# Nine of the thirteen 1,000-row tables by one-hot matmuls instead of seven, in chunks of 128 rows, with two one-hot buffers

## The chip, the cores and the metric

The kernel runs on one core of one Trainium2 chip. The metric is the device time of one execution in microseconds (us), of which three runs are shown for the kernel before. Its engines are named as the profile names them: PE is TensorE (PEld its weight loads), DVE is VectorE, ACT is ScalarE, POOL is GpSimd, SP is SyncE, whose queue carries only DMA issues here.

## The reference

A recommendation model: 2048 samples, 26 embedding tables of 128 columns, a dense feature vector of 128, all products between pairs of the 27 vectors of a sample, and three dense layers.

```python
e = stack([tbl_f[ids[:, f]] for f in range(26)], axis=1)      # 2048 x 26 x 128
sd = einsum('bfd,bd->bf', e, dense)                             # 26 products with the dense vector
ss = einsum('bfd,bgd->bfg', e, e)                               # all pairs; the 325 above the diagonal
z = concatenate([dense, sd, ss[:, iu, ju]], axis=1)
h = maximum(concatenate([z, dense], axis=1) @ W_top1 + b_top1, 0)   # 607 -> 512
h = maximum(h @ W_top2 + b_top2, 0)                              # 512 -> 256
y = h @ W_top3                                                   # 256 -> 1
```

Thirteen of the 26 tables have 1,000 rows, four 1,250, eight 12,500 and one 125,000. All numbers are float32.

## The kernel before

The 2048 samples go in 8 groups of 256 (`GROUP`), a group in 2 tiles of 128 samples (`TILES`). Each of POOL, PE, ACT and DVE runs its own program, a hardware loop (`Fori`) whose body holds two groups, h = 0 and 1; PE, ACT and DVE run three turns of it and then the last two groups written out. The order on each engine is written by hand; semaphores join them.

**Gathered tables.** For 19 tables (`GATHERED`) POOL issues one indirect DMA per tile and table (L350), 38 a group, into `E`, which holds four tiles, so two groups. Gathers of one tile come in five runs (`TRUNS`, four slots each, the dense vector being slot 0). Ahead of tile 0 of the second group POOL waits for `w1_ready` and `w2_ready` (L346), since the raw weights lie in the last two tiles of `E` until DVE has made their residuals. SP loads the indices of a group (L294) when PE has transposed the last unit of the group two earlier.

**Picked tables.** Seven of the 1,000-row tables (`PICKED`, `NX`) stay in SBUF, split in a rounded part and a residual (`table_hi`, `table_lo`). A table is 8 chunks (`VC`) of 125 rows (`VP`). For each table and group DVE compares the ids with the row numbers of each chunk, 8 instructions on 256 columns, into one of three buffers of `onehot` (`RING`; `make_onehot`, L683). PE multiplies: `pick(k)` is 16 matmuls of 256 columns, hi and lo of 8 chunks, into half of a bank (L367). ACT copies two picks at once into `ET` (`copy_picked`, L549).

**The order of a group on PE** (`group`, L415): Gram matmuls of 6 of the 16 units (`AHEAD`); the transposes of tile 1's gathered rows in five units, banks E0, E1, H0, H1, E0 (L394); the other 10 Gram units; `fill("G")`; 12 matmuls of the first layer on the dense vector (L430); `fill("L1X")`; 13 transposes of the Gram blocks, stage GT (L441); `fill("GT")`; two units of transposes of Z, stage ZT (L454); `fill("ZT")`; 36 matmuls of the first layer (L466, L472); `fill("L1")`; 24 matmuls of the second (L488, L494); `fill("L2")`; the last layer (L504). A fill holds the picks of the *next* group, by the table `FILL`, and in stages L1 and L2 the transposes of the next group's tile 0.

**ACT** copies Gram blocks (L574), the transposed rows of three of five units (L539), the dot products (L588, `copy_dots`), and makes the rounded parts (L583, L593, L597, L610) and half of the ReLUs (L605, L614). ACT's `fill` copies a pair of picks in the stage in which its second pick stands. **DVE** makes the one-hots: `MIDDLE` of them at the group's start, up to `LATE` after the dense residual (L707), the others after the residuals of Z (L718, L723). After these come the residuals of the hidden layer (`h1_lo`, L734), two ReLUs (L740) and its row copies (L696). A one-hot waits until PE has used its buffer (L679, L681).

**Start.** SP loads each raw table in two pieces into one of three buffers (`STAGE`, L316) and the ids of the picked tables to all partitions (L308). ACT rounds each table (L640), DVE makes one-hot and residual (L683, L769), PE picks and transposes by `PROLOGUE_T`. Then DVE makes the weights' residuals (L781 to L786), and the first group begins.

Of the kernel before, what the change touches and what calls it, by code (L numbers as in the profile page):

```python
# [33 lines left out]
P = 128  # L34
BATCH = 2048
D = 128
NF = 26
# [6 lines left out]
ROWS = NJ * SLOTS - 1  # L44
VOCAB = [1000, 1000, 12500, 1250, 125000, 1250, 1250, 1000, 12500, 1000, 12500, 1000, 12500,
         1000, 1000, 12500, 1000, 12500, 1000, 1000, 12500, 1250, 12500, 1000, 1000, 1000]
NX = 7
SMALL = 1000
VC = 8
VP = SMALL // VC  # L50
PICKED = [f for f in range(NF) if VOCAB[f] == SMALL][:NX]
GATHERED = [f for f in range(NF) if f not in PICKED]
NG = len(GATHERED)
# [18 lines left out]
       NMAIN[0] + NP * (s % 2) + runs(range(REST[s % 2][0], s, 2)) for s in range(NF)]  # L72
H1, H2 = 512, 256
M1, M2 = H1 // P, H2 // P
RING = 3
STAGE = 3
HALF = (NX + 1) // 2

# [5 lines left out]
GTUNITS = [list(range(s, min(s + 8, NF), 2)) for s in range(0, NF, 8)]  # L84
PICK_UNITS = [list(range(k, min(k + 2, NX))) for k in range(0, NX, 2)]

FILL = {"G": [0], "L1X": [], "GT": [1, 2], "ZT": [3, 4], "L1": [5], "L2": [6]}

NT = len(TRUNS)
T_FILL = {"L1": range(NT // 2), "L2": range(NT // 2, NT)}  # L90

PROLOGUE_T = [range(0), range(0), range(0, 2), range(2, 3), range(3, 4), range(4, NT), range(0)]
LATE = 5
MIDDLE = 2


# [32 lines left out]
def build(nc, dense, idx, rows, gathered_tables, picked_tables, w1p, w1a, w1b, b1, w2, b2, w3,  # L129
          ident_in, vid_in, y):  # L130
    with ExitStack() as ctx:  # L131
        def sb(name, shape, dt=F32):
            return ctx.enter_context(nc.sbuf_tensor(name, shape, dt))

        def sem(name):
            return ctx.enter_context(nc.semaphore(name))

        idx_sb = [sb(f"idx{h}", [P, TILES, NG], U32) for h in (0, 1)]
        dense_sb = [sb(f"dense{h}", [P, TILES, D]) for h in (0, 1)]
        rows_sb = [sb(f"rows{q}", [P, n, GROUP], I32) for q, n in enumerate((HALF, NX - HALF))]  # L140
        E = sb("E", [P, 2 * TILES, NG, D])
# [3 lines left out]
        raw = shared[:, 0:STAGE * VC * D].rearrange("p (n m) -> p n m", n=STAGE)  # L145
        G = shared[0:ROWS, 0:NF * NP].rearrange("q (f p) -> q f p", p=NP)
        Z = shared[:, NF * NP:NF * NP + NJ * ZCOLS].rearrange("p (j m) -> p j m", j=NJ)
        y_row = shared[0:1, NF * NP + NJ * ZCOLS:NF * NP + NJ * ZCOLS + 2 * GROUP].rearrange("a (h s) -> a h s", h=2)
        table_hi = sb("table_hi", [P, NX, VC * D], F32R)
        table_lo = sb("table_lo", [P, NX, VC * D], F32R)  # L150
        onehot = sb("onehot", [P, RING, VC, GROUP], F32R)
        zT_hi = sb("zT_hi", [P, len(CHUNK), GROUP], F32R)
# [38 lines left out]
        raw_loaded = [sem(f"raw_loaded{n}") for n in range(STAGE)]  # L191
# [53 lines left out]
        def picked(i, h, k):  # L245

            return i * (2 * NX) + (h * NX + k + 1)
# [35 lines left out]
        def group_no(i, h):  # L283
            return i * 2 + h
# [5 lines left out]
        @block.sync  # L290
        def _(sync):
            def load_gather_inputs(i, h):
                g = group_no(i, h)
                sync.dma_start(idx_sb[h][:, :, :],  # L294
                               idx[bass.ds(g * TILES, TILES), :, :].rearrange("t p f -> p t f")
                               ).then_inc(idx_loaded[h], 16)
                sync.dma_start(dense_sb[h][:, :, :],
                               dense[bass.ds(g * TILES, TILES), :, :].rearrange("t p d -> p t d")
                               ).then_inc(dense_loaded[h], 16)

            def load_rows(i, h, first=False):
                for q in (0, 1):
                    tables = range(q * HALF, min((q + 1) * HALF, NX))
                    if not first:

                        sync.wait_ge(onehot_ready, picked(i, h - 1, tables[-1]))
                    src = rows[:, tables[0]:tables[-1] + 1, bass.ds(group_no(i, h) * GROUP, GROUP)]
                    sync.dma_start(rows_sb[q][:, 0:len(tables), :], src.to_broadcast([P, len(tables), GROUP])  # L308
                                   ).then_inc(rows_loaded[q], 16)

            def load_raw(n):
                if n >= STAGE:
                    sync.wait_ge(lo_ready, n - STAGE + 1)
                src = picked_tables[n].rearrange("(p c) d -> p (c d)", c=VC)
                for a, b in ((0, 112), (112, VP)):
                    sync.dma_start(raw[a:b, n % STAGE, :], src[a:b, :]).then_inc(raw_loaded[n % STAGE], 16)  # L316

            load_gather_inputs(0, 0)
            load_raw(0)
            load_rows(0, 0, first=True)  # L320
            load_raw(1)
            load_raw(2)
            load_gather_inputs(0, 1)
            for n in range(3, NX):
                load_raw(n)
            load_rows(0, 1)
            with sync.Fori(1, NGROUP // 2) as i:
                for h in (0, 1):

                    wait_full(sync, ("T", len(TUNITS) - 1), i - 1, h)  # L330
                    load_gather_inputs(i, h)
                    load_rows(i, h)
            for h in (0, 1):
                sync.wait_ge(y_stored[h], NGROUP // 2 * 16 + 1)
# [23 lines left out]
        def _(pe):  # L358
            def pick(k, i, h, first=False):
# [5 lines left out]
                for c in range(VC):  # L365
                    for part in (table_hi, table_lo):
                        last = nc.tensor.matmul(  # L367
                            bank[BANK[use]][:, (k % 2) * GROUP:(k % 2 + 1) * GROUP],
                            part[0:VP, k, c * D:(c + 1) * D], onehot[0:VP, k % RING, c, :],
                            start=(c == 0 and part is table_hi), stop=(c == VC - 1 and part is table_lo))  # L370
                last.then_inc(onehot_used, 1)

            def fill(stage, i, h, more):

                if more:
                    transpose_rows(T_FILL.get(stage, ()), i, h + 1)
                    for k in FILL[stage]:
                        pick(k, i, h + 1)
# [136 lines left out]
            for k in range(NX):  # L515
                pe.wait_ge(lo_ready, k + 1)
                pick(k, 0, 0, first=(k // 2 < 2))
                if k == 0:
                    pe.wait_ge(consts_loaded, 16 * 2)
                transpose_rows(PROLOGUE_T[k], 0, 0)  # L520
            with pe.Fori(0, NGROUP // 2 - 1) as i:
# [7 lines left out]
        def _(act):  # L529
# [23 lines left out]
            def fill(stage, i, h, more):  # L553

                if more:
                    copy_rows(T_FILL.get(stage, ()), i, h + 1)
                    for unit, ks in enumerate(PICK_UNITS):
                        if ks[-1] in FILL[stage]:
                            copy_picked(unit, i, h + 1)
# [76 lines left out]
            act.dma_start(w3_sb[:, :], w3).then_inc(weights_loaded, 16)  # L636

            for n in range(NX):
                act.wait_ge(raw_loaded[n % STAGE], 32 * (n // STAGE + 1))
                nc.scalar.activation(table_hi[0:VP, n, :], raw[0:VP, n % STAGE, :], ACT.Copy).then_inc(hi_ready, 1)  # L640
                if n == 1:
                    act.dma_start(w1p_raw[:, :, :], w1p.rearrange("(c p) m -> p c m", p=P)).then_inc(w1_loaded, 16)
                    act.dma_start(w1a_raw, w1a).then_inc(w1_loaded, 16)
                    act.dma_start(w1b_raw, w1b).then_inc(w1_loaded, 16)
                    act.dma_start(w2_raw, w2.rearrange("(c p) m -> p c m", p=P)).then_inc(w2_loaded, 16)
                if n == NX - 2:

                    act.wait_ge(w1_loaded, 16 * 3)
                    nc.scalar.activation(w1p_hi[:, :, :], w1p_raw[:, :, :], ACT.Copy).then_inc(w1_hi_ready, 1)

                for unit, ks in enumerate(PICK_UNITS):
                    if ks[-1] == n - 1:
                        copy_picked(unit, 0, 0)
                if n > 0:
                    copy_rows(PROLOGUE_T[n - 1], 0, 0)
            copy_picked(len(PICK_UNITS) - 1, 0, 0)
            copy_rows(PROLOGUE_T[NX - 1], 0, 0)
            act.wait_ge(w1d_sum, 1)
# [11 lines left out]
        def _(dve):  # L670
            def make_onehot(k, i, h, first=False):
# [5 lines left out]

                if k >= RING:
                    dve.wait_ge(onehot_used, picked(i, h, k - RING))  # L679
                elif not first:  # L680
                    dve.wait_ge(onehot_used, picked(i, h - 1, range(k, NX, RING)[-1]))  # L681
                for c in range(VC):
                    last = nc.vector.tensor_scalar(onehot[0:VP, k % RING, c, :], rows_sb[q][0:VP, k % HALF, :],  # L683
                                                   vid[0:VP, c:c + 1], None, op0=ALU.is_equal)
                last.then_inc(onehot_ready, 1)
# [14 lines left out]
            def group(i, h, more=True):  # L700
# [10 lines left out]
                if more:  # L711
                    for k in range(MIDDLE, LATE):
                        make_onehot(k, i, h + 1)
# [13 lines left out]
                if more:  # L727
                    for k in range(LATE, NX):
                        make_onehot(k, i, h + 1)
# [35 lines left out]
            for n in range(NX):  # L765
                make_onehot(n, 0, 0, first=True)

                dve.wait_ge(hi_ready, n + 1)
                nc.vector.tensor_tensor(table_lo[0:VP, n, :], raw[0:VP, n % STAGE, :],  # L769
                                        table_hi[0:VP, n, :].bitcast(F32), op=ALU.subtract).then_inc(lo_ready, 1)  # L770
                if n > 0:
                    copy_rows(PROLOGUE_T[n - 1], 0, 0)
            copy_rows(PROLOGUE_T[NX - 1], 0, 0)

# [70 lines left out]
```

## Time and profile before

| what | value |
|---|---|
| three runs | 422.33 us median (418.8 to 423.1) |
| profiled execution, its span from first to last instruction | 423.7 us |
| PE matmuls | 355.1 us busy, 84% |
| PE weight loads | 343.4 us, 81% |
| POOL | 296.9 us, 70% |
| ACT | 276.4 us, 65% |
| DVE | 232.0 us, 55% |
| DMA | 34.34 MB, mean 81 GB/s |
| mean granted clock of PE | 0.952 |

The profile is of one execution, whose span is 423.7 us; the profile gives no other time of it. Busy time is the time in which an engine runs at least one instruction; PE's matmuls are pipelined, so that its pace is read from the starts of its instructions rather than from its busy time. An idle time is put down to what released the engine last; "issue" means that the profile shows nothing that was waited for. The granted clock is given as a share of 2.4 GHz.

### The profile page before, as it was taken

What the parts mean: (1) busy time and instruction counts of PE and PEld (TensorE: products, weight loads), DVE (VectorE), ACT (ScalarE), POOL (GpSimd) and SP (SyncE); (2) the same over time, 40 slices, a digit from 0 to 9 for tenths busy, and PEclk for the clock granted to TensorE, in tenths of its full rate; (3) what the DMA queues carried; (4) which work ended last, traced back from release to release, by engine and by line L of the source; (5) the groups of instructions that cost most, each with busy time, mean ns of one, the idle gap of its engine ahead of it and who ended that gap; (6) DMA issues with size and microseconds to landing.
All of it is one profiled execution on the core that took longest, in us unless ns stands there. A gap on an engine that the chain in (4) does not pass through costs nothing.

```text
span 423.7 us, 8988 instructions
## 1 busy us (share of the span) xinstructions
PE 355.1 (84%) x3002; PEld 343.4 (81%) x3002; DVE 232.0 (55%) x589; ACT 276.4 (65%) x881; POOL 296.9 (70%) x308
## 2 busy tenths in 40 slices
PE   0367769997999869997999869997899969999777
PEld 0367769896989769896989769896899959898766
DVE  0589962666367642667258633667247634562132
ACT  2045857667884667767875577767675667848762
POOL 5777777777777777777777777777777777777000
PEclk9988969999999969999999989999899989999879
DMA  5699322651232222632225322422223522121000
GB/s 120 171 266 280 98 72 51 106 88 52 71 99 64 83 65 56 100 87 56 65 76 86 81 65 56 100 87 56 65 68 90 84 52 57 50 57 51 13 2 0
DMA packets 24565, 34.34 MB, mean 81 GB/s; under 512 B 8291, under 2 KB 18155, under 8 KB 24534
## 3 DMA queue, kind: packets, MB, share of 16 engines
q0 software_dynamic: 9728, 19.94, 17.5%
q1 hardware_dynamic: 12854, 12.13, 14.8%
q10 hardware_dynamic: 1952, 1.92, 1.8%
q8 instruction: 12, 0.20, 0.2%
q14 instruction: 19, 0.16, 0.1%
HBM read 33.96 MB, written 0.01 MB: 80 GB/s over the span
## 4 chain that ended last, share of the span: by engine, by line
POOL 69%; issue 23%; PE 4%; ACT 3%; DMA 1%; POOLq 0%; DVE 0%
POOL E L350 69%; ACT shared L574 1%; PE bank_H L466 1%; ACT shared L588 1%; PE bank_T L409 1%; DMA E<-in_tbl,idx 1%; PE bank_H L472 0%; DMA idx<-in_idx 0%; PE bank_G L409 0%; PE bank_T L454 0%; POOLq L131 0%; PE bank_H L510 0%; DVE shared L740 0%; PE bank_H L488 0%; PE bank_E L394 0%
## 5 line engine op out<-in xcount | busy, mean ns | idle before, releaser
L350 POOL DMA_INDIRECT E<-in_tbl,idx x304 | 296.7, 976 | 95.5 <-issue 92.3
L683 DVE TENSOR_SCALAR onehot<-rows,vid 125x256 fp32r<-125x256 int32 x448 | 140.7, 386 | 72.8 <-PE bank_E L367 61.7
L367 PE MATMUL bank_E<-onehot,table_hi 125*128 125x256 f32 x448 | 116.4, 297 | 25.0 <-DVE table_lo L769 21.4
L367 PE MATMUL bank_E<-onehot,table_lo 125*128 125x256 f32 x448 | 112.6, 289 | 0.0
L367 PEld LDWEIGHTS bank_E<-onehot,table_hi 125*128 125x128 f32 x448 | 88.5, 197 | 26.2 <-DVE table_lo L769 22.4
L367 PEld LDWEIGHTS bank_E<-onehot,table_lo 125*128 125x128 f32 x448 | 88.6, 198 | 0.0
L574 ACT ACTIVATE shared<-bank_T 107x104 f32<-107x104 f32 (+3 forms) x256 | 72.9, 355 | 14.0 <-PE bank_T L409 7.1
L574 ACT ACTIVATE shared<-bank_G 26x104 f32<-26x104 f32 (+3 forms) x256 | 74.2, 357 | 3.0 <-PE bank_G L409 2.5
L409 PEld LDWEIGHTS bank_T<-ET 128*107 128x107 f32 x512 | 55.4, 187 | 10.1 <-ACT ET L549 4.5
L409 PE MATMUL bank_T<-ET 128*107 128x104 f32 x512 | 58.8, 272 | 5.7 <-ACT shared L574 3.2
L409 PE MATMUL bank_G<-ET 128*107 128x104 f32 x512 | 60.1, 276 | 0.0
L409 PEld LDWEIGHTS bank_G<-ET 128*107 128x107 f32 x512 | 57.4, 192 | 0.0
L549 ACT ACTIVATE ET<-bank_E 128x512 f32<-128x512 f32 (+1 forms) x32 | 32.5, 1016 | 11.6 <-PE bank_E L367 11.0
L588 ACT ACTIVATE shared<-bank_T 64x104 f32<-64x104 f32 (+7 forms) x120 | 27.7, 231 | 17.2 <-PE bank_T L441 15.8
L394 PE MATMUL bank_E<-ident,E 128*128 128x128 f32 x88 | 14.0, 297 | 26.4 <-DMA E<-in_tbl,idx 26.4
L394 PEld LDWEIGHTS bank_E<-ident,E 128*128 128x128 f32 x88 | 10.6, 151 | 28.3 <-issue 21.5
L539 ACT ACTIVATE ET<-bank_E 128x512 f32<-128x512 f32 x16 | 17.8, 1113 | 19.5 <-PE bank_E L394 19.5
L466 PE MATMUL bank_H<-zT_hi,w1p_hi 126*128 126x256 f32 (+2 forms) x96 | 24.8, 293 | 0.0
L466 PE MATMUL bank_H<-zT_hi,w1p_lo 126*128 126x256 f32 (+2 forms) x96 | 24.5, 290 | 0.0
L707 DVE TENSOR_TENSOR xT_lo<-ET,xT_hi 128x256 fp32r<-128x256 f32 x8 | 5.0, 629 | 34.4 <-ACT xT_hi L583 34.4
L605 ACT ACTIVATE shared<-bank_H,b_sb 128x256 f32<-128x256 f32 x16 | 6.7, 471 | 23.3 <-PE bank_H L472 23.3
L640 ACT ACTIVATE table_hi<-shared 125x1024 fp32r<-125x1024 f32 x7 | 7.4, 1054 | 21.0 <-DMA shared<-in_tbl 21.0
(79 smaller groups left out, 479.4 us busy)
## 6 DMA issues: line engine op xcount, KB each, us to landing
E<-in_tbl,idx POOLq DMA_INDIRECT x304, 2.5
rows<-in_rows SPq DMA_DIRECT2D x8, 512.0 KB
shared<-in_tbl SPq DMA_DIRECT2D x7, 448.0 KB
rows<-in_rows SPq DMA_DIRECT2D x8, 384.0 KB
dense<-in_dense SPq DMA_DIRECT2D x8, 128.0 KB, 2.6
E<-in_w1p ACTq DMA_DIRECT2D x1, 768.0 KB, 13.0
E<-in_w ACTq DMA_DIRECT2D x1, 512.0 KB, 22.5
shared<-in_tbl SPq DMA_DIRECT2D x7, 52.0 KB
```

Of the source, the lines that this page charges most:

```text
L350: pool.indirect_dma_start(out=E[:, h * TILES + t, table, :], out_offset=None, in_=gathered_tables[table], in_offset=bass.IndirectOffsetOnA ...
L367: last = nc.tensor.matmul(bank[BANK[use]][:, (k % 2) * GROUP:(k % 2 + 1) * GROUP], part[0:VP, k, c * D:(c + 1) * D], onehot[0:VP, k % RING ...
L394: last = nc.tensor.transpose(bank[b][:, k * P:(k + 1) * P], src, ident[:, :])
L409: last = nc.tensor.matmul(bank[b][0:ROWS, k * NJ * NF:(k + 1) * NJ * NF].rearrange("m (j f) -> m j f", j=NJ), ET[:, p, :, :].rearrange("d ...
L466: nc.tensor.matmul(l1_out(m), w[0:n, c, m * P:(m + 1) * P], zT_hi[0:n, c, :], start=False, stop=False)
L539: nc.scalar.activation(et_slots(t, s, n), bank[b][:, 0:n * P].rearrange("d (f j q) -> d f j q", f=n, j=NJ), ACT.Copy).then_inc(bank_empty[ ...
L549: nc.scalar.activation(ET[:, :, :, s:s + n].rearrange("d p j f -> d f j p"), bank[b][:, 0:n * GROUP].rearrange("d (f j p) -> d f j p", f=n ...
L574: nc.scalar.activation(G[0:rows, :, 4 * u:4 * u + 4].rearrange("m f k -> m k f"), src[:, :, j, :], ACT.Copy).then_inc(block_copied if j el ...
L588: copy_dots(act, lambda out, in_: nc.scalar.activation(out, in_, ACT.Copy), dot_units(0, more), i, h)
L605: last = nc.scalar.activation(h1T[:, m, :], l1_out(m), ACT.Relu, bias=b1_sb[:, m:m + 1])
L640: nc.scalar.activation(table_hi[0:VP, n, :], raw[0:VP, n % STAGE, :], ACT.Copy).then_inc(hi_ready, 1)
L683: last = nc.vector.tensor_scalar(onehot[0:VP, k % RING, c, :], rows_sb[q][0:VP, k % HALF, :], vid[0:VP, c:c + 1], None, op0=ALU.is_equal)
```

## The change

Two more tables are picked (`NX` 9), two fewer gathered (17). A chunk has 128 rows: the host pads a picked table with 24 zero rows to 1,024, and a raw table is loaded by one DMA. `onehot` has two buffers. The fills, `PROLOGUE_T` and `LATE` are set anew for nine picks; ids of picked tables are now loaded five and four tables at a time (`HALF` is 5). The space reserved in SBUF for the descriptors of POOL's DMAs goes from the default 16,384 to 8,192 bytes a partition.

```diff
-NX = 7
+NX = 9
 SMALL = 1000
 VC = 8
-VP = SMALL // VC
+VP = P
...
-RING = 3
+RING = 2
...
-FILL = {"G": [0], "L1X": [], "GT": [1, 2], "ZT": [3, 4], "L1": [5], "L2": [6]}
+FILL = {"G": [0], "L1X": [1], "GT": [2, 3], "ZT": [4, 5], "L1": [6, 7], "L2": [8]}
...
-PROLOGUE_T = [range(0), range(0), range(0, 2), range(2, 3), range(3, 4), range(4, NT), range(0)]
-LATE = 5
+PROLOGUE_T = [range(0), range(0), range(0, 1), range(1, 2), range(2, 3), range(3, 4), range(4, NT), range(0), range(0)]
+LATE = 6
...
-                src = picked_tables[n].rearrange("(p c) d -> p (c d)", c=VC)
-                for a, b in ((0, 112), (112, VP)):
-                    sync.dma_start(raw[a:b, n % STAGE, :], src[a:b, :]).then_inc(raw_loaded[n % STAGE], 16)
+                sync.dma_start(raw[:, n % STAGE, :], picked_tables[n].rearrange("(p c) d -> p (c d)", c=VC)
+                               ).then_inc(raw_loaded[n % STAGE], 16)
...
-                act.wait_ge(raw_loaded[n % STAGE], 32 * (n // STAGE + 1))
+                act.wait_ge(raw_loaded[n % STAGE], 16 * (n // STAGE + 1))
...
-    for f in range(NF):
+    for f in GATHERED:
         host[f"tbl_{f}"] = np.ascontiguousarray(inputs[f"tbl_{f}"])
-    nc = bacc.Bacc("TRN2", target_bir_lowering=False, num_devices=1)
+    for f in PICKED:
+        padded = np.zeros((VP * VC, D), np.float32)
+        padded[:SMALL] = inputs[f"tbl_{f}"]
+        host[f"tbl_{f}"] = padded
+    nc = bacc.Bacc("TRN2", target_bir_lowering=False, num_devices=1, dynamic_dma_scratch_size=8192)
```

## Rows read from the trace of the kernel before

**Rows 1.** The page: busy time of the engines, and the chain that ended last.

```profile
PE 355.1 (84%) x3002; PEld 343.4 (81%) x3002; DVE 232.0 (55%) x589; ACT 276.4 (65%) x881; POOL 296.9 (70%) x308
...
POOL 69%; issue 23%; PE 4%; ACT 3%; DMA 1%; POOLq 0%; DVE 0%
```

**Rows 2.** A group by line: busy us, mean ns | idle us before, releasers.

```profile
L350 POOL DMA_INDIRECT E<-in_tbl,idx x304 | 296.7, 976 | 95.5 <-issue 92.3 <-DMA idx<-in_idx 3.2
```

**Rows 3.** One line, L350: ns min/median/max, first and last start in us.

```profile
L350 POOL DMA_INDIRECT E<-in_tbl,idx x304: 940/945/2913, 3.7 to 391.7; - x152
...
DMA to landing us min/median/max: 2.4/2.5/15.0
```

**Rows 4.** Waits of the run: us in total, times, longest us.

```profile
PE bank_E L394 <- DMA E<-in_tbl,idx: 26.4, 8, 4.2
...
ACT shared L574 <- issue: 6.3, 2, 3.3
```

**Rows 5.** Timeline of PE: start us, us [idle before <-releaser].

```profile
47.44 1.75 PE L409 MATMUL bank_T<-ET 128*107 128x104 f32 x16 [0.73 <-ACT ET L549]
...
201.75 0.65 PE L394 MATMUL bank_E<-ident,E 128*128 128x128 f32 x4 [2.77 <-DMA E<-in_tbl,idx]
...
212.00 0.28 PE L430 MATMUL bank_H<-xT_hi,w1d_hi 128*128 128x256 f32 x1
...
213.27 0.28 PE L430 MATMUL bank_H<-xT_hi,w1d_lo 128*128 128x256 f32 x1
...
214.52 0.36 PE L367 MATMUL bank_E<-onehot,table_hi 125*128 125x256 f32 x1
...
218.43 0.60 PE L454 MATMUL bank_T<-ident,shared 128*126 128x128 f32 x4
219.93 0.66 PE L454 MATMUL bank_T<-ident,shared 128*113 128x128 f32 x4 [0.90 <-ACT shared L588]
...
242.88 1.75 PE L409 MATMUL bank_T<-ET 128*107 128x104 f32 x16 [1.45 <-ACT shared L574]
...
250.07 0.65 PE L394 MATMUL bank_E<-ident,E 128*128 128x128 f32 x4 [3.69 <-DMA E<-in_tbl,idx]
...
293.28 1.04 PE L394 MATMUL bank_H<-ident,E 128*128 128x128 f32 x8
298.50 0.65 PE L394 MATMUL bank_E<-ident,E 128*128 128x128 f32 x4 [4.19 <-DMA E<-in_tbl,idx]
...
384.79 1.72 PE L409 MATMUL bank_T<-ET 128*107 128x104 f32 x16 [0.29 <-ACT ET L549]
...
394.24 0.66 PE L394 MATMUL bank_E<-ident,E 128*128 128x128 f32 x4 [2.22 <-DMA E<-in_tbl,idx]
```

**Rows 6.** Stretch after a wait: us, busy by engine, granted clock, DMA share, GB/s.

```profile
250.60:254.00 3.40, 3.40 (x26) 3.40 (x25) 1.68 (x5) 3.00 (x8) 2.51 (x3) 0.62 0.32 83
```

**Rows 7.** Timeline of DVE, from the late one-hots to the second residual.

```profile
222.99 5.04 DVE L683 TENSOR_SCALAR onehot<-rows,vid 125x256 fp32r<-125x256 int32 x16
...
228.85 0.88 DVE L740 TENSOR_SCALAR shared<-bank_H,b_sb 128x256 f32<-128x256 f32 x2
230.43 0.69 DVE L734 TENSOR_TENSOR h1T_lo<-shared,h1T_hi 128x512 fp32r<-128x512 f32 x1 [0.70 <-ACT h1T_hi L610]
```

**Rows 8.** Timeline of ACT: a copy of picks, a copy of tile 1's rows.

```profile
219.85 1.13 ACT L549 ACTIVATE ET<-bank_E 128x512 f32<-128x512 f32 x1
...
293.90 1.11 ACT L539 ACTIVATE ET<-bank_E 128x512 f32<-128x512 f32 x1
```

**Rows 9.** Timelines of DVE and, last row, POOL at the end of the start.

```profile
40.80 2.54 DVE L683 TENSOR_SCALAR onehot<-rows,vid 125x256 fp32r<-125x256 int32 x8
43.26 1.21 DVE L769 TENSOR_TENSOR table_lo<-shared,table_hi 125x1024 fp32r<-125x1024 f32 x1
...
48.78 1.28 DVE L786 TENSOR_TENSOR w_lo<-E,w_hi 128x1024 fp32r<-128x1024 f32 x1 [0.25 <-ACT w_hi L661]
...
51.31 0.95 POOL L350 DMA_INDIRECT E<-in_tbl,idx  x1 [0.30 <-issue]
```

## Prediction

> **What bounds the kernel now.** I read the page's shares and its chain of waits first [rows 1]. POOL is busy 70% of the span and PE 84%, yet the chain that ended last is 69% POOL and 23% "issue". It is one line: the indirect gathers. The reader is to see in [rows 2, 3] that there are 304 of them, 0.945 us each (median), from 3.7 to 391.7 us with gaps that are all "issue": 388.0/303 = 1.28 us a gather, 38 gathers and so 48.3 to 48.7 us a group. The only wait of weight in PE's list on a gather is once per group, 26.4 us in 8 [rows 4].
>
> The timeline of PE shows what that wait is worth [rows 5]. PE's period is 250.07 - 201.75 = 48.3 us, nearly its mean (384.79 - 47.44)/7 = 48.2; in it PE waits 3.69 us for the last gather of the group's second tile. So POOL sets the pace, but PE is only 3.7 to 4.2 us behind it. This is the number on which the case turns: whatever takes more than 4 us a group off POOL is cut off there, and whatever PE gains in work counts from there.
>
> PE's own chain per group, at full clock: 48.3 - 3.69 = 44.6, and in every second group another 1.45 us is a wait for ACT's first Gram copies [rows 5] (at 242.88), which ACT begins late after an "issue" gap that comes twice in the run [rows 4], where the hardware loop turns. That leaves **43.2 us** for an ordinary group. The next period ends with a wait of 4.19, so 44.2, and holds a stretch after the first wait in which the granted clock was 0.62, most of it the 1.2 GHz level [rows 6]; 3.4 us at half speed is the 1 to 1.7 us more. The two agree.
>
> **The change, part by part.**
> POOL: two tables fewer, 4 gathers a group, 34 instead of 38: 34 x 1.28 = 43.5 us a group.
>
> PE, matmuls: two more picks. Two picks take from 214.52 to 218.43, 3.91 us [rows 5], so +3.9. Transposes: 4 fewer at (1.04 - 0.27)/7 = 0.11 us, 0.27 being what one takes alone [rows 5] (at 293.28): -0.44. Chunks of 128 instead of 125 rows: the trace has no pick of 128 rows. Matmuls of the same 256 columns with 128 rows start 1.27/11 = 0.1155 us apart, a pick's 1.95/16 = 0.122. From below nothing, from above 16 x 9 x 0.0065 = 0.9 a group; the difference is partly the first matmul of a stage, so I take half, -0.45. The Trainium skill, TensorE: Matmul & The Clock Gate, section Back-to-back issue gap, gives columns/2.4 + 2.5 ns for isolated matmuls at full clock; that is 109 ns, it would make nine picks 1.9 us cheaper a group and the whole estimate about 10 us lower. The rows disagree: no stage of 256 columns is under 0.115, and the rows decide.
>
> PE chain without waits that are new: 43.2 + 3.9 - 0.44 - 0.45 = **46.2 us**. It is above POOL's 43.5. PE takes over, POOL runs ahead until the E buffers stop it, and the wait for gathers goes.
>
> What is late next, when that wait goes. (a) Behind it lies another. PE's last transpose unit of tile 1 uses bank E0, which ACT copies out until 293.90 + 1.11 = 295.0, while PE was done with the unit before at 294.3 [rows 8, 5]: 0.7 us in place of 4.2 (where the loop turns, ACT is later still; I take 1.3). (b) In the code ACT now copies picks 0 and 1 in stage L1X, ahead of the dot copies; it must wait for pick 1 to end, then needs 1.0 us [rows 8] (at 219.85). Before, they could begin once the four transposes of the first GT unit were done, 0.45 and a signal of 0.15 after pick's end; now 0.2 + 0.95 (the next instruction overlaps the end of a copy of 1.13), so 1.15 after it. PE waits for their end ahead of its second ZT unit, now 0.90 [rows 5] (at 219.93): +0.55.
>
> (c) Two one-hot buffers. DVE makes one-hots 6, 7 and 8 ahead of the first h1 residual, and one-hot 8 needs buffer 0, free only when pick 6 is done; pick 6 stands in PE's L1 fill. Before, the late one-hots waited for picks long past: DVE made two without a gap in 5.04 us and had the residual in time [rows 7]. Count from the end of pick 6: +0.2 signal, +2.52 one-hot 8, +0.7 residual 0 = 3.4; PE, past pick 7 (1.95) and eight matmuls of L2 (0.92), wanted it at 2.9, so 0.5 wait (0.2 and 0.1 for a signal are my allowance). Then DVE's two ReLUs 0.88, ACT's rounding with its signals 0.70 (the gap ahead of 230.43), 0.1: second half at 5.2 where PE could begin at 3.9 to 4.0: 1.2 to 1.3 more. Together +1.85. Queued behind the waiting one-hot 8 are residual 0, the ReLU, residual 1 and a row copy; PE and ACT wait for the first three. (d) The other one-hots: number 3 waits for pick 1, which ends 5.3 us after the first pick's start (two picks, 12 dense matmuls), and is ready at 8.1; PE asks at 8.4, after 13 transposes and pick 2; numbers 4 and 5 come 1.5 us early. Nothing, with a margin of 0.3 us; bounds 0 and +0.5.
>
> Group: 46.2 + 0.7 + 0.55 + 1.85 = **49.3 us**, and twice +2.05 at the loop's turn.
>
> Start. PE's first Gram begins at 47.44 [rows 5], held by DVE, which goes through one-hot and residual table by table with little idle between: 43.26 - 40.80 + 1.2 = 3.65 us a table [rows 9]. Two more: +7.3, so 54.7. Table and row loads grow by 1.6 MB, and six of the nine table loads are issued only when DVE has freed a buffer; bounds -1 and +4. Moving a table in one transfer rather than two: one issue less, nothing, since loads land under DVE's work. POOL must wait for the weights' last residual, 48.78 + 1.28 + 7.3 = 57.4, which its 39th gather did not before and its 35th, due at 51.31 [rows 9], now does: 6 us, hidden, since group 1 needs its last gather at 109 us and gets it at 57.6 + 34 x 1.28 + 2.5 = 103.6.
>
> Descriptor ring: at most about 12 gathers were under way (15.0 us to landing, [rows 3]) and only in the loading stage; in the groups 2. If half the ring held fewer, POOL would wait there, inside its new 6 us. Nothing; above, +2. ACT: the added pick copy (1.0) and the two shorter row copies cancel.
>
> Last group: from 384.79 it is 38.9 us; without its gather wait of 2.22 and two transposes, with 0.7 of (a): 37.
>
> **Sum:** 54.7 + 7 x 49.3 + 2 x 2.05 + 37 = 440.9 us of span, against 423.7 profiled. The median before, 422.33, is 1.4 below that span, so **439 us**.
>
> **Rivals.**
> A, the added picks fill holes, no new wait appears: (a) to (c) zero. 54.7 + 7 x 46.2 + 2.9 + 36.3 = 417.3, so 416. The place is DVE's one-hot 8; it decides if it is ready under 2 us after pick 6. For: PE's clock stays up, and half of the cost of 128 rows I left out. Against: one-hot 8 can't begin before pick 6 ends, and DVE needs 2.52 us for it [rows 7]. Chance 0.15.
> B, half of the new waits, 7 x 3.1 / 2 = 11 us, falls away, and 128 rows give the full 0.9 a group, 3 us more: 439 - 14 = 425. The place is (a) and (b), where ACT's lag was read in groups that still had a wait for gathers. Chance 0.15.
> C, the faster side as a mechanism of its own: POOL stays the bound. 57.6 + 238 x 1.27 = 360, + 31 of tail = 391. It needs a PE chain under 43.5 us a group, with 3.5 us of work added to 43.2. Chance 0.03.
> D, PE bound and worse: one-hot 3 late, half-clock stretches after the new waits (each 1 to 1.7 us), load stage 4 later: 54.7 + 4 + 7 x 50.8 + 4 + 38 = 456. Chance 0.07.
> That the change does less than it says (gathers not fewer) the diff excludes.
>
> **How the numbers follow.** Forecast 0.60 with its own range 430 to 446 (start -1 to +4, 128 rows -3 to +3, waits by 0.5 a group). A measurement of this kernel tells about 1% from no change: 418.1 to 426.6 is the same. Faster: A mostly and C, 0.17. Same: B, part of A, 0.14. Slower: forecast and D, 0.69. The range 417 to 447 leaves out C, half of A, D.
>
> **What would show it.** POOL with waits other than "issue" and done near 400; no wait of PE for gathers after group 0; PE's Gram starts 49 to 50 us apart; a pause in L2 for ACT and DVE; DVE's one-hot waiting for PE ahead of residual 0; first Gram near 55. It is wrong if the period is below 47.5 (then (c) is not there, or picks cost under 1.8) or if the first Gram is near 48.

## The result and the profile after

The changed kernel takes 450.94 us in the median (449.99 to 451.86, 4 runs), the kernel before 422.72 us beside it; the ratio is 1.0675, 95% interval 1.0639 to 1.0711. It is slower, as forecast, but by 28 us and not by 17, and outside the range, whose top was 447. The profiled execution has a span of 448.9 us, 2.0 below the median; the sum of the prediction was 440.9 of span. So the working misses 8.0 us of span. The step from span to median misses 3.4 more: the prediction took 1.4 off, by comparing the span of one execution with the median of others, and 2.0 would have had to be added.

The page of the changed kernel: busy time, transfers of instructions, and the chain that ended last.

```profile
PE 378.5 (84%) x3226; PEld 363.3 (81%) x3226; DVE 269.7 (60%) x719; ACT 272.3 (61%) x891; POOL 260.0 (58%) x276
...
q8 instruction: 31, 0.51, 0.5%
...
PE 55%; ACT 21%; DVE 12%; issue 6%; DMA 5%; SPq 1%; ACTq 0%
```

Against [rows 1] POOL has left the chain (it was 69% of it) and PE, ACT and DVE are on it. PE's busy share is 84% in both, which is why it doesn't tell which engine bounds. The line of instruction transfers reads queue, packets, MB and share. It turns out to be the most telling line of the page; the kernel before had

```profile
q8 instruction: 12, 0.20, 0.2%
```

Its waits (us in total, times, longest us), those that answer to [rows 4] and the new ones ("longest" is that of a single wait):

```profile
POOL E L349 <- issue: 81.7, 268, 0.3
...
ACT h1T_hi L609 <- DVE shared L739: 53.2, 8, 7.7
...
POOL E L349 <- DVE w_lo L785: 12.9, 1, 12.9
...
PE bank_T L453 <- ACT shared L587: 10.5, 8, 1.4
...
PE bank_T L408 <- issue: 8.8, 2, 4.4
...
PE bank_E L393 <- ACT ET L538: 6.6, 8, 1.0
...
PE bank_H L487 <- ACT h1T_hi L609: 6.2, 8, 0.8
```

PE waits for no gather any more; POOL issued its last at 367.1 us. In place of the 26.4 us of gather waits stand those for ACT's copy of bank E0 (L393, the prediction's (a)), for the dot copies (L453, (b)), for the second half of the hidden layer (L487, (c)), and one that the prediction did not have: `PE bank_T L408 <- issue`, twice, 4.4 us. ACT's wait for DVE's ReLUs, 53.2 us in 8 where it was 13.5 before, is (c) seen from ACT.

PE's timeline (start us, us, instruction): the two matmuls of the last layer close every group, so their starts give the periods.

```profile
104.83 0.59 PE L503 MATMUL bank_H<-shared,ones 128*1 128x256 f32 x2
...
153.96 0.59 PE L503 MATMUL bank_H<-shared,ones 128*1 128x256 f32 x2
...
209.00 0.59 PE L503 MATMUL bank_H<-shared,ones 128*1 128x256 f32 x2
...
258.16 0.59 PE L503 MATMUL bank_H<-shared,ones 128*1 128x256 f32 x2
...
263.16 3.21 PE L408 MATMUL bank_T<-ET 128*107 128x104 f32 x16 [4.41 <-issue]
...
314.14 0.59 PE L503 MATMUL bank_H<-shared,ones 128*1 128x256 f32 x2
```

The periods are 49.1, **55.0**, 49.2, **56.0**; the two after these are 49.5 and 49.1. The ordinary ones fit the 49.3 of the prediction. The two long ones are where PE's loop turns. At the second PE ends its group at 258.75 and begins the next at 263.16, and then takes 3.21 us for 16 Gram matmuls that take 1.75 otherwise [rows 5]. The granted clock of that stretch (busy by engine, clock, DMA share, GB/s):

```profile
262.00:266.50 4.50, 3.34 (x18) 3.34 (x19) 1.31 (x5) 0.78 (x3) 3.58 (x4) 0.50 0.25 64
```

0.50 is the 1.2 GHz level, entered after PE had stood idle for 4.4 us. So the 8 us of span that the sum missed are: start 56.21 rather than 54.7, +1.5; seven groups 357.5 rather than 349.2, +8.3; last group, from 413.72, 35.2 rather than 37, -1.8. The 8.3 lie in the two turns, which took 5.9 and 6.8 us, 12.7 together, where the sum had 4.1 for both.

### The profile page after: what moved, and what is told of

It reads as the page before. It is cut to its first block, busy times and chain, and to the rows that moved or that the text cites. A ratio compares the mean times of both kernels' runs of the same rounds, so it can differ in the third digit from the quotient of the medians.

```text
span 448.9 us, 9596 instructions
## 1 busy us (share of the span) xinstructions
PE 378.5 (84%) x3226; PEld 363.3 (81%) x3226; DVE 269.7 (60%) x719; ACT 272.3 (61%) x891; POOL 260.0 (58%) x276
## 4 chain that ended last, share of the span: by engine, by line
PE 55%; ACT 21%; DVE 12%; issue 6%; DMA 5%; SPq 1%; ACTq 0%
PE bank_E L366 19%; PE bank_T L408 9%; PE bank_G L408 9%; ACT shared L587 9%; DVE onehot L682 7%; ACT shared L573 7%; PE bank_H L465 5%; DMA shared<-in_tbl 5%; PE bank_H L471 2%; PE bank_T L393 2%; PE bank_H L429 2%; ACT ET L538 2%; DVE table_lo L768 2%; DVE shared L739 2%; ACT ET L548 1%
## 5 line engine op out<-in xcount | busy, mean ns | idle before, releaser
L349 POOL DMA_INDIRECT E<-in_tbl,idx x272 | 259.8, 955 | 107.8 <-issue 81.7
L682 DVE TENSOR_SCALAR onehot<-rows,vid 128x256 fp32r<-128x256 int32 x576 | 176.5, 379 | 102.4 <-PE bank_E L366 90.1
L366 PE MATMUL bank_E<-onehot,table_hi 128*128 128x256 f32 x576 | 147.7, 294 | 29.7 <-DVE table_lo L768 23.5
L366 PE MATMUL bank_E<-onehot,table_lo 128*128 128x256 f32 x576 | 143.7, 287 | 0.0
L366 PEld LDWEIGHTS bank_E<-onehot,table_hi 128*128 128x128 f32 x576 | 113.1, 196 | 31.4 <-DVE table_lo L768 24.9
L366 PEld LDWEIGHTS bank_E<-onehot,table_lo 128*128 128x128 f32 x576 | 113.4, 197 | 0.0
L548 ACT ACTIVATE ET<-bank_E 128x512 f32<-128x512 f32 (+1 forms) x40 | 42.2, 1055 | 59.7 <-PE bank_E L366 59.6
L408 PE MATMUL bank_T<-ET 128*107 128x104 f32 x512 | 57.2, 267 | 11.4 <-issue 8.8
L408 PEld LDWEIGHTS bank_T<-ET 128*107 128x107 f32 x512 | 53.2, 181 | 15.3 <-issue 14.9
L408 PE MATMUL bank_G<-ET 128*107 128x104 f32 x512 | 55.1, 262 | 0.0
L408 PEld LDWEIGHTS bank_G<-ET 128*107 128x107 f32 x512 | 52.7, 179 | 0.0
L609 ACT ACTIVATE h1T_hi<-shared 128x512 fp32r<-128x512 f32 x16 | 10.1, 631 | 53.5 <-DVE shared L739 53.2
L453 PE MATMUL bank_T<-ident,shared 128*126 128x128 f32 (+1 forms) x64 | 10.8, 293 | 12.0 <-ACT shared L587 10.5
L453 PEld LDWEIGHTS bank_T<-ident,shared 128*126 128x126 f32 (+1 forms) x64 | 7.6, 166 | 14.6 <-issue 13.8
L465 PEld LDWEIGHTS bank_H<-zT_hi,w1p_hi 126*128 126x128 f32 (+2 forms) x96 | 19.0, 198 | 0.0
## 6 DMA issues: line engine op xcount, KB each, us to landing
rows<-in_rows SPq DMA_DIRECT2D x8, 640.0 KB, 10.5
```

The costliest lines, as they stand in the source:

```text
L349: pool.indirect_dma_start(out=E[:, h * TILES + t, table, :], out_offset=None, in_=gathered_tables[table], in_offset=bass.IndirectOffsetOnA ...
L366: last = nc.tensor.matmul(bank[BANK[use]][:, (k % 2) * GROUP:(k % 2 + 1) * GROUP], part[0:VP, k, c * D:(c + 1) * D], onehot[0:VP, k % RING ...
L408: last = nc.tensor.matmul(bank[b][0:ROWS, k * NJ * NF:(k + 1) * NJ * NF].rearrange("m (j f) -> m j f", j=NJ), ET[:, p, :, :].rearrange("d ...
L453: last = nc.tensor.transpose(bank[b][0:n, j * P:(j + 1) * P], Z[:, j, c0:c0 + n], ident[:, :])
L465: nc.tensor.matmul(l1_out(m), w[0:n, c, m * P:(m + 1) * P], zT_hi[0:n, c, :], start=False, stop=False)
L548: nc.scalar.activation(ET[:, :, :, s:s + n].rearrange("d p j f -> d f j p"), bank[b][:, 0:n * GROUP].rearrange("d (f j p) -> d f j p", f=n ...
```

## Experiments

All ratios are to the kernel before, timed beside each run; the spans are those of one profiled execution each. An edit is against the changed kernel where nothing else is said. Three questions: what the turn is, what each predicted wait is worth, and whether PE's distance behind POOL was read rightly.

### Is it PE's loop? (e1)

```diff
-            with pe.Fori(0, NGROUP // 2 - 1) as i:
+            for i in range(NGROUP // 2 - 1):
                 group(i, 0)
                 group(i, 1)
```

> The changed kernel with PE's loop alone written out for all groups; nothing else differs. Theory F: at each turn of its loop PE has to fetch the loop's instructions again, in the changed kernel only (its two groups at a turn are 5.8 and 6.6 us longer than the others, one with 4.41 us of 'issue' and a Gram at half clock). Then the groups at the former turns take 49.3 like the others: span 448.9 - 2 x 6 = 437, no 'issue' of PE over 1 us there. Rival G: the turn is slow because ACT or DVE turn late and PE only shows it: 447 to 449, the same wait now named after ACT.

444.37 us, ratio 1.0489 (1.0431 to 1.0547), span 442.5: 6.4 less than the changed kernel's, where 12 were expected. No "issue" of PE of this kind is left. The groups at the former turns take 51.5 and 51.7, the others 49.1 to 49.6. The timeline of PE at the first former turn shows what holds the rest:

```profile
155.08 0.59 PE L503 MATMUL bank_H<-shared,ones 128*1 128x256 f32 x2
156.08 1.72 PE L408 MATMUL bank_T<-ET 128*107 128x104 f32 x16 [0.41 <-ACT ET L548]
160.79 1.98 PE L408 MATMUL bank_T<-ET 128*107 128x104 f32 x16 [1.48 <-ACT shared L573]
```

That wait for ACT is the one of [rows 5] at 242.88; ACT's own loop still turns, and a turn now costs 2.1 to 2.3 us, near the 2.05 of the prediction. The two turns do not add up, one hides behind the other. ACT's waits for its first Gram copies show it, in the changed kernel's timeline at its second turn and then in e1's list of waits:

```profile
264.97 0.72 ACT L573 ACTIVATE shared<-bank_T 107x104 f32<-107x104 f32 x2 [5.80 <-PE bank_T L408]
```

```profile
ACT shared L573 <- issue: 6.3, 2, 3.2
```

In the changed kernel ACT is back in time and waits for PE. Of the 5.9 and 6.8 us of its turns, 5.7 and 6.6 had passed when PE began its first transpose after the turn (at 165.15 and 270.27), by PE's gap and its Gram matmuls at half clock. So a turn there is PE's whole, and ACT's 2.2 us, which the prediction had counted, come to light only when PE's is gone. That is why e1 gave back 3.5 and 4.3 us at the two turns and not 6.

### Is it the length of the loop? (e7, with e3 as its base)

Eight picks with three one-hot buffers (e3, below) showed 13 instruction transfers, and 48.3 and 48.4 us for the groups at a turn against 45.9, ACT's wait alone:

```profile
q8 instruction: 13, 0.21, 0.2%
```

To that kernel e7 adds instructions of PE, but no work:

```diff
                 last.then_inc(onehot_used, 1)
+                for _ in range(5):
+                    pe.sem_inc(pe_turns, 1)
```

> Eight picks, three buffers, loops kept, and five semaphore increments of PE after each pick that nobody waits for: 40 more PE instructions a group, about as many more as the ninth pick would bring, with no more work. Theory F (the length of PE's loop decides whether it is fetched again at each turn): instruction transfers go from 13 to about 31 as with nine picks, the two groups at a turn grow by some 4 us, span 413 + 8 = 421, the other groups stay within 0.5 of 45.9. Rival G (it is something that nine picks or two buffers do): transfers stay at 13 and the span at 413 to 415.

420.80 us, ratio 0.9939 (0.9907 to 0.9972), 5.9 us above the 414.89 of e3; span 420.5 against 413.1, where 421 was expected. Its page and its PE timeline:

```profile
q8 instruction: 31, 0.51, 0.5%
...
144.40 0.59 PE L505 MATMUL bank_H<-shared,ones 128*1 128x256 f32 x2
...
149.75 3.20 PE L410 MATMUL bank_T<-ET 128*107 128x104 f32 x16 [4.75 <-issue]
...
196.81 0.59 PE L505 MATMUL bank_H<-shared,ones 128*1 128x256 f32 x2
...
242.62 0.59 PE L505 MATMUL bank_H<-shared,ones 128*1 128x256 f32 x2
```

The group at this turn takes 52.4 us, at the other 50.3, and the ordinary ones stay at 45.8: what nine picks showed, with eight. So the count of instructions in PE's loop decides, not what they do: with the loop of eight picks the transfers of the whole run stay at 13, with 80 instructions more in its body they go to 31, and PE stands 4.8 and 3.3 us at the turns and restarts near half clock (0.50 and 0.56 granted in the 3.5 us after). This is shown; that the transfers at the turn are what PE stands for is read from e7 and e1 together.

The Trainium skill, Runtime: NRT & Kernel Launch, section Instruction fetch mechanics, says that a taken branch whose target is not in the sequencer's current window has to fetch the target's page before it goes on. The runs agree, and add that a body short enough is not fetched again (12 and 13 transfers in the whole run, with three passes through the loop).

### The one-hot ahead of the residual (e2)

```diff
-                    for k in range(LATE, NX):
+                    for k in range(LATE, NX - 1):
                         make_onehot(k, i, h + 1)
...
                 h1_lo(1)
                 if more:
                     copy_rows(T_FILL["L1"], i, h + 1)
+                    make_onehot(NX - 1, i, h + 1)
```

> The changed kernel with one-hot 8 made by DVE after the second hidden residual and the row copy of stage L1, instead of ahead of the first residual. Theory: the waits of PE in the second layer (0.2 + 0.8 us by name, some 1.3 us by its starts) vanish: 7 x 1.3 = 9 us less, 440 span. Rival: pick 8 now waits for its one-hot, since this can begin only some 2.5 us before PE asks for it, and takes the gain back: 447 to 451.

443.46 us, ratio 1.0444 (1.0389 to 1.0498). The ordinary groups fall from 49.1-49.2 to 47.6-47.7: 1.5 us each, slightly more than expected, and the waits of L487 and L493 are gone but for the last group. The median fell by 7.5 us, where 9 were expected and seven groups at 1.5 would give 10.5. The profiled execution is the longest of the five (447.42 us, span 445.6; the others have spans of 440.4 to 441.9), and in it the turns had grown: one "issue" is 7.5 us, the other 5.8. The mechanism stands; a part of its gain is missing, and in the one execution that was profiled it was paid at the turns. The changed kernel's timeline of DVE shows what e2 undoes:

```profile
240.49 5.04 DVE L682 TENSOR_SCALAR onehot<-rows,vid 128x256 fp32r<-128x256 int32 x16
249.01 2.33 DVE L682 TENSOR_SCALAR onehot<-rows,vid 128x256 fp32r<-128x256 int32 x8 [3.48 <-PE bank_E L366]
251.26 0.68 DVE L733 TENSOR_TENSOR h1T_lo<-shared,h1T_hi 128x512 fp32r<-128x512 f32 x1
251.97 0.87 DVE L739 TENSOR_SCALAR shared<-bank_H,b_sb 128x256 f32<-128x256 f32 x2
253.54 0.69 DVE L733 TENSOR_TENSOR h1T_lo<-shared,h1T_hi 128x512 fp32r<-128x512 f32 x1 [0.69 <-ACT h1T_hi L609]
```

One-hots 6 and 7 go through as the two of [rows 7] did; one-hot 8 stands 3.48 us for pick 6, and the residual, the ReLUs and the second residual stand behind it.

### PE's distance behind POOL (e4)

The edit is against the kernel before. Two of the 19 gathered tables are loaded plainly by SP, 128 fixed rows for each tile, so POOL has 34 gathers a group and PE's work stays. The kernel leaves out the look-up in these two tables; its output is not the reference's.

```diff
+PLAIN = (9, 17)
...
                             for table in range(max(s, 1) - 1, s + n - 1):
+                                if table in PLAIN:
+                                    continue
                                 pool.indirect_dma_start(
...
+            def load_plain(h):
+                for t in range(TILES):
+                    for table in PLAIN:
+                        sync.dma_start(E[:, h * TILES + t, table, :], gathered_tables[table][0:P, :]
+                                       ).then_inc(plain_loaded[h * TILES + t], 16)
...
```

> The kernel before, with the gathers of tables 9 and 17 of the gathered ones replaced by plain loads of their first 128 rows on SP's queue, so that POOL has 34 gathers a group as in the changed kernel; what is computed with these two tables is then not the reference's. PE's work is the same as before, 7 picks. Theory: PE's own chain is 43.2 + 0.7 = 43.9 a group and PE bounds by a hair: 47.4 + 7 x 43.9 + 4 + 37 = 396. Rival: the chain behind the gather wait is longer than I read it (ACT's copies, other waits), 46 or more a group: 410 and over.

404.06 us, ratio 0.9530 (0.9481 to 0.9579), span 405.2; the profiled execution is the longest of five, the other spans are 401.7 to 402.9. From the waits for bank E0, one per group, the period of PE in groups without a gather wait:

```profile
155.80 0.66 PE L411 MATMUL bank_E<-ident,E 128*128 128x128 f32 x4 [1.07 <-ACT ET L556]
...
199.55 0.66 PE L411 MATMUL bank_E<-ident,E 128*128 128x128 f32 x4 [0.75 <-ACT ET L556]
...
245.49 0.66 PE L411 MATMUL bank_E<-ident,E 128*128 128x128 f32 x4 [1.07 <-ACT ET L556]
```

43.75 and, over the turn, 45.9 us: 43.9 was expected from the prediction's numbers, and the 2.2 more are its 2.05. This span is 9 us above the expected 396, and the 9 lie in the start: the first Gram began at 56.59 (before 47.44), and PE had waited 8.87 us there for one of the added loads. So the kernel before had 4.6 us a group between POOL's 48.3 and PE's 43.75, and no more.

### Eight picks with three buffers, or two (e3, e11)

```diff
-NX = 9
+NX = 8
-RING = 2
+RING = 3
-FILL = {"G": [0], "L1X": [1], "GT": [2, 3], "ZT": [4, 5], "L1": [6, 7], "L2": [8]}
+FILL = {"G": [0], "L1X": [], "GT": [1, 2], "ZT": [3, 4], "L1": [5, 6], "L2": [7]}
...
-LATE = 6
+LATE = 5
```

> Eight picked tables of 128-row chunks, three one-hot buffers, half the descriptor space, loops kept; fills G 0, GT 1 2, ZT 3 4, L1 5 6, L2 7. 36 gathers a group. Theory (PE and POOL trade 4 us of slack): POOL 36 x 1.28 = 46.1 a group, PE 43.2 + 1.93 - 0.22 + 0.7 = 45.6, so POOL bounds by a hair: 3.7 + 288 x 1.28 + 31 = 403, or up to 412 if PE's start is 3.7 later and its turns cost 2 each. If PE's loop of this size is fetched again at each turn as well (theory F with a threshold below it), some 8 to 12 us more. Rival: any added pick makes PE the bound and slower, over 422.

414.89 us, ratio 0.9785 (0.9732 to 0.9839), span 413.1, where 403 to 412 was expected: below the kernel before, by some 2%, though the interval leaves open whether it is more or less than 2. Period 45.87, expected 45.6 for PE and 46.1 for POOL; PE has no wait for gathers left, so PE sets it. The start is 3 us later than before (first Gram at 50.34).

e11 is e3 with `RING = 2`.

> Eight picks with two one-hot buffers instead of three; fills and loops as in the run with three. One-hot 7 now needs the buffer of pick 5, which stands in PE's L1 fill, and is made ahead of the first hidden residual. Theory: the same 1.3 to 1.5 us a group as with nine: group 47.3, span 413.1 + 7 x 1.4 = 423, PE waits in the second layer by name 1 us a group. Rival: with only two picks in flight at that stage the wait hides, span 413 to 415.

426.14 us, ratio 1.0102 (1.0066 to 1.0138); the profiled execution, span 421.5, is the shortest of eight. The period of PE where no loop turns, and from the list of waits the one that e3 has only once, with 0.3 us:

```profile
291.05 0.59 PE L503 MATMUL bank_H<-shared,ones 128*1 128x256 f32 x2
...
338.41 0.59 PE L503 MATMUL bank_H<-shared,ones 128*1 128x256 f32 x2
...
PE bank_H L487 <- ACT h1T_hi L609: 6.2, 8, 0.8
```

47.36 against 45.87 (the other ordinary groups 47.2 to 47.6): 1.5 us for the third buffer's loss, the same as nine picks showed, with the same wait by name. Here the transfers stay at 13, so this term is free of the turns.

### 128 rows and one load per table (e8, e9)

e8 sets `VP = SMALL // VC` and loads a table in pieces of 112 and 13 partitions as before; e9 keeps 128 rows and loads 112 and 16.

> The changed kernel with chunks of 125 rows again, and tables loaded in two pieces as before. The prediction took 0.05 us a pick for 128 rows. Theory: the matmul's rows cost nothing of note; 0.03 us a pick, 0.3 a group, 2 us in all: span 448 to 452. Rival: 128 rows save 0.1 a pick, 0.9 a group: 455 and over.

> The changed kernel, 128 rows, with each raw table loaded in two pieces (112 and 16 partitions) rather than one. The run with 125 rows in two pieces (112 and 13) started its groups 5 us later. If it is the second issue on SP's queue: 5 us here too, span 453 to 454. If it is the piece of 13 partitions: the start stays, span 448 to 450.

455.24 us (ratio 1.0754, 1.0719 to 1.0790) and 454.91 us (1.0768, 1.0706 to 1.0831); spans 453.7 and 452.7. The ordinary period with 125 rows is 49.1, with 128 rows 49.1: the rows are worth nothing. What both runs lose, 4.0 and 4.3 us of the median, is in the start, and it comes with the second piece, of 13 partitions or of 16: the groups begin 4.0 us (e9, first Gram at 60.24) to 4.9 us (e8, 61.15) later than in the changed kernel. In the changed kernel SP issues the loads of tables 1 and 2 within 8.0 us of the start; in e8 the four issues take until 12.9, 1.9 to 2.6 us each, behind the loads of the ids. ACT then waits for every table's load, in the changed kernel for those of tables 1 and 2 alone. The rounding of table 3 in the changed kernel and then in e9:

```profile
30.98 1.08 ACT L639 ACTIVATE table_hi<-shared 128x1024 fp32r<-128x1024 f32 x1
```

```profile
34.62 1.06 ACT L641 ACTIVATE table_hi<-shared 128x1024 fp32r<-128x1024 f32 x1 [1.53 <-DMA shared<-in_tbl]
```

### The descriptor space (e10)

```diff
-    nc = bacc.Bacc("TRN2", target_bir_lowering=False, num_devices=1)
+    nc = bacc.Bacc("TRN2", target_bir_lowering=False, num_devices=1, dynamic_dma_scratch_size=8192)
```

> The kernel before with half the space for the descriptors of POOL's DMAs, nothing else. Theory: never full, POOL's gaps stay 0.30 us: ratio 1.00 within 0.5%. Rival: POOL waits in the start, where gathers take up to 15 us to land, and being the bound there, it adds 2 us or more.

The edit is against the kernel before. 422.54 us, ratio 0.9993 (0.9955 to 1.0030). POOL's gaps stay at 92.3 us in 303, 0.3 at the longest. Nothing, as predicted. The run shows something else, though: with the same loads as before, PE's first Gram comes 4.3 us later than the 47.44 of [rows 5], and is hidden behind POOL:

```profile
51.70 3.21 PE L409 MATMUL bank_T<-ET 128*107 128x104 f32 x16 [0.72 <-ACT ET L549]
```

DVE stood longer there for rounded tables, 4.91 and 2.61 us where it was 3.63 and 0.77. Whether that is the spread between executions or the descriptor space, one profile of each kernel can't tell.

### Nine picks with the waits undone (e5)

e1 and e2 together, and ACT's `fill("L1X")` moved behind `copy_dots`.

> Nine picks with three things undone at once: PE's loop written out, one-hot 8 after the second hidden residual, and ACT's copy of picks 0 and 1 after the dot copies instead of ahead of them. If the parts add up: 442.5 (loop written out) - 7 x 1.5 (one-hot 8, as its run showed) - 7 x 0.5 (ZT wait from 1.38 back to 0.9) = 428.5 span, group 47.1. PE's matmuls of two more picks remain, and it stays slower than before, if by little. Rival: once these waits are gone another stands in their place (one-hot 3 or 8 late for its pick), 433 and over; or the picks' matmuls were not the cost at all, under 420.

437.20 us, ratio 1.0323 (1.0288 to 1.0358), span 436.4. The sum did not come out. The ZT wait fell from 1.38 to 0.90, but the next pick then waited for the copy that had been moved:

```profile
232.10 0.66 PE L453 MATMUL bank_T<-ident,shared 128*113 128x128 f32 x4 [0.90 <-ACT shared L586]
233.29 0.35 PE L366 MATMUL bank_E<-onehot,table_hi 128*128 128x256 f32 x1 [0.52 <-ACT ET L548]
```

so (b) only changed its name, and the period is 47.9, not below e2's 47.6 to 47.7. At the turns ACT's "issue" grew to 4.7 us (3.2 in e1), PE waited 3.0 us for it and ran the next Gram matmuls slower (16 in 2.74 us), and these groups take 52.2 and 52.5. That ACT's turn costs more here is seen, its cause is not settled. Nine picks stay slower than seven even so.

### The best version (e6)

e3 with the loops of PE, ACT and DVE written out.

> Eight picks, three buffers, with the loops of PE, ACT and DVE written out. In the run with loops the two groups at a turn took 48.3 rather than 45.9, after an ACT 'issue' of some 3 us. Theory: that is ACT's turn, and it goes: 413.1 - 2 x 2.4 = 408. Rival: the written-out program is fetched all the time and costs elsewhere, 413 or more.

410.94 us, ratio 0.9708 (0.9678 to 0.9737), span 409.6: 3.5 of the 4.8 us expected. Every period is now 45.84 to 45.87:

```profile
143.51 0.59 PE L503 MATMUL bank_H<-shared,ones 128*1 128x256 f32 x2
...
189.37 0.59 PE L503 MATMUL bank_H<-shared,ones 128*1 128x256 f32 x2
```

The groups gained the 4.8; in the two profiles the start lost some of it again (the first group closes at 97.67, in e3 at 95.14), from a cause that was not looked for. With 25 instruction transfers in line no wait for them shows in the groups: it is the branch back that costs, not the fetching.

## Why the prediction was right in direction and wrong in size

**POOL hands over to PE: right.** E4 measured PE's chain at 43.75 where 43.9 had been worked out, e3 and the changed kernel measured one and two picks more. POOL issued its last gather at 367.1, though, not near 400. Rivals A and C are out: e5, with the waits mostly undone, still has 47.9 a group. So is B: the new waits are there almost in full, and 128 rows gave nothing.

**The ordinary group, 49.3: right (49.1 to 49.5), and by luck to the tenth, since two terms are off and cancel.** (a) 0.7, measured 0.75 in e4 and 0.8 a group in the changed kernel (6.6 in 8). (b) 0.55, by the wait's length 1.38 - 0.90 = 0.48; e5, which undid it, gained nothing by it. (c) 1.85, measured 1.5 by e2 and by e11 alike. The credit of 0.45 for 128 rows was nothing (e8). Taking the nearest row and halving the difference was reasonable, but the difference of 0.0065 us between matmuls was not one of rows. The formula that the prediction quoted from the Trainium skill (TensorE: Matmul & The Clock Gate, section Back-to-back issue gap) and set aside would have been further off: by the estimate drawn from it nine picks would be 1.9 us a group cheaper.

**The loop's turn, 2.05: the step that failed.** It was carried over as ACT's wait plus a little, from groups in which PE's own turn cost nothing. The change adds 64 pick instructions of PE a group (32 matmuls with their weight loads) and takes 8 away. That no step of the sum asked what more instructions do, beside their work, is the mistake. Measured: 5.9 and 6.8 us above an ordinary group, 12.7 for both where 4.1 were counted. That cost is PE's own turn, which the sum had at nothing; ACT's 2.2, which it had right, lies hidden behind it (e1), and e7 shows the cause. No row of the kernel before shows that two more picks would bring this on; its 12 instruction transfers mean something only beside the 31.

**The start, 54.7: measured 56.21,** inside its bounds, again by terms that cancel. With two loads a table, as before, the first Gram is at 60.24 in e9, 12.8 later than the 47.44 from which the prediction counted, and 8.5 later than the 51.70 of e10, which has the same loads as before. So the two more tables may have cost much more than 7.3, or the base of 47.44 was that of an early start; which, is open. The single load, priced at nothing because "loads land under DVE's work", gives 4.0 of it back. DVE does wait in the start, for table 1: it went idle for 6.29 us there, 3.63 before.

**POOL's new wait in the start:** 6 us were expected, 12.9 measured, since its first 34 gathers were done at 46.5 rather than 51.3, and the weights' last residual only at 58.7 rather than 57.4. Hidden, as expected: PE waits for no gather.

**Descriptor space:** nothing, e10. **Last group:** 37, measured 35.2. **Span to median:** 1.4 down, measured 2.0 up. Every execution on record whose span is known took 1.8 to 1.9 us longer than its span, of all these kernels. By this step the profiled execution of the kernel before took about 425.5 us (an estimate), 3 above its median: the prediction took a difference between executions for the step from span to time. One profile without its own time can't tell that, and the range should have held some 3 us for it.

The ordinary group was the prediction's 49.3; two turns, 8.6 us above what was counted for them, were enough to leave the range. Rival D had a sum of 456 by other means (a late one-hot 3, half-clock stretches after new waits); its half-clock stretches came, but behind the turns, not behind the waits.

## What to carry to other kernels

Before work is moved off the bounding engine, read from one steady group how far the next engine is behind; here it was 4.6 us a group, one pick (1.9) fitted in it and two with their waits did not. Count what a change adds to the body of a hardware loop as instructions too, and look at the page's line of instruction transfers: if it jumps while the loop is kept, suspect the turns, and try the loop shortened or written out. When a ring loses a buffer, look at what is queued behind the instruction that now waits; moving that instruction behind the urgent ones gave back all that the buffer had cost per group.

## What the runs showed of the hardware

A PE loop of two groups with eight picks was not fetched again at its turns (13 transfers in the run); with 80 more instructions of no work it was (31), and PE stood 3.3 to 4.8 us each time, and up to 7.5 in e2, followed by a stretch at or near the 1.2 GHz level. PE's program written out fetched nearly as often (25 and 26) without such a wait. By the page's counts of PE's instructions a body with eight picks holds 1,556 matmuls and weight loads, with nine 1,612, beside a few others; the length at which it changes lies between these two, and was not narrowed further.

ACT's turn costs PE 2.1 to 2.5 us where PE's own costs nothing, and 4.3 and 4.6 in e5; why is not settled. Matmuls with 125 and with 128 rows run at the same pace (49.1 us a group with either). A second issue per table on SP's queue cost the start 4.0 us with the same bytes (e9) and 4.9 with a few less (e8).
